# Layer 0 attention: two more pairs of probability tiles are added before TensorE sums them, this time on VectorE

## The chip, the cores and the metric

The kernel is one program that runs on all eight cores of a Trainium2 chip. The network has two images; four cores work on each, every one of them computes the attention of layer 0 for its whole image and, where it can, a quarter of the later work. The metric is the device time of the slowest core, the median over several executions. Within a core five engines run their own instruction streams and meet at semaphores: TensorE (PE, with its weight loads as PEld), VectorE (DVE), ScalarE (ACT), GpSimd (POOL) and SyncE (SP), which here only issues transfers.

## The reference, cut to what matters

Layer 0 of the network is a softmax attention over the 2304 pixels of an image, 8 heads of 32 channels, followed by a mixture of experts; layer 1 is another attention and another mixture. The change touches only the first attention:

```
q, k, v = split(einsum('oc,bchw->bohw', w_qkv, x))          # 8 heads, 32 channels, N = 2304
attn = softmax(einsum('bhdk,bhdq->bhkq', k, q) * SCALE, axis=-2)   # over the keys
out  = einsum('bhdk,bhkq->bhdq', v, attn)
```

For each query the kernel needs the sum over keys of exp(score - maximum) times v, and the sum over keys of exp(score - maximum) alone. It is the second sum, the softmax's denominator, that the change computes in another way.

## The kernel before, in words

`softmax_attention` (L589) works in 18 units: two groups of four heads, times nine blocks of 256 queries. A unit has 18 steps, one for each tile of 128 keys (the code's `kt`, 0 to 17). Everything below is written out in full, so an engine's order of work is the order in which these loops emit it.

In pass i of its loop TensorE does this: the scores of step i+2 (`scores`, L784, 16 matmuls into one of two PSUM buffers `s_ps`), one product of the running maxima of the next unit (`item`, L765, four matmuls into one of three banks `m_ps`), the sums of a pair of steps where one is due (`pair_sums`, L820), a second product, the step's own sums where it belongs to no pair (L803), its values (L796), and in some passes a third product. ScalarE turns scores into probabilities (L911, a tile `prob` of 128x1024 float32, six of them in a ring) and does odd jobs between: it scales and splits the experts' weights and multiplies one tap of a 3x3 convolution in steps 2, 4, 13 and 15. VectorE reduces every product of the maxima to its maximum (L938); TensorE may reuse a bank of `m_ps` only when VectorE has reduced what it held, three products back.

The denominator is a matmul of `prob` with ones. A step's own sums take four float32 matmuls (`sum_products`). To spare half of them, GpSimd adds `prob` of steps 0 and 1, 2 and 3, up to 10 and 11 (six pairs, L1021) into `prob2`, a ring of two, and TensorE sums the result four passes later. Steps 12 to 17 have their own sums. GpSimd's loop runs over pairs; behind the last pair of a unit (slot 5) it computes the low halves of the split weights (`remainder`, L1005, four pieces, in units 1 to 16) and up to two additions of convolution taps (`add_product`, L994). By the bounds in the code that is two additions in units 2 to 6 and 11 to 15, one in units 1, 7, 10 and 16, none in units 0, 8, 9 and 17. In unit 9 twelve small additions (`add_taps`, L980) stand ahead of the four pieces.

Of the kernel before, what the change touches and what calls it, by code (L numbers as in the profile page):

```python
# [22 lines left out]
ALU = mybir.AluOpType  # L23
# [13 lines left out]
KT = N // P  # L37
# [511 lines left out]
QUAD = P // HD  # L549
# [3 lines left out]
UNITS = GROUPS * Q_UNITS  # L553
# [28 lines left out]
def items_by(step):  # L582


    ahead = min(step + 1 + ITEM_LEAD, (step + 1) * (KT + ITEM_RAMP) // KT)
    return min(UNITS * ITEMS, ITEMS + ahead * ITEMS // KT)


def softmax_attention(core, qk_dram, v_dram, v_cm, w_tap, b_tap, out_cm, ident, row_valid_dram, experts_in, w_dram, x_sorted, share_dram):  # L589
# [9 lines left out]
    w1, w2, ln_g = experts_in  # L599
    PROBS = 6  # L600
    PACK = 8
    PAIR_STEPS = (0, 2, 4, 6, 8, 10)
    PAIR_DELAY = 4
    PAIRED = len(PAIR_STEPS)
    SPLIT_FROM = 5
    TAP_ORDER = [(0, 0), (0, -1), (0, 1)] + [(dy, dx) for dy in (-1, 1) for dx in (-1, 0, 1)]
    TAP_ROWS = 16
# [7 lines left out]
    with ExitStack() as ctx:  # L615
# [4 lines left out]
        prob = core.sb(ctx, "prob", [P, PROBS, QUAD, QB])  # L620
        prob2 = core.sb(ctx, "prob2", [P, 2, QUAD, QB])
# [16 lines left out]
        acc_ps = core.ps(ctx, "acc_ps", [P, 2 * QB])  # L638
        names = ("rows_in", "gain_in", "zero_set", "zeros_stored", "scored", "weighed",
                 "valued", "paired", "summed", "taken", "sums_packed", "inverted", "shares_in", "divided", "item_made", "item_taken", "row_ready",  # L640
                 "neg_ready", "rows_made", "tap_made", "tap_step", "tap_added", "scaled", "hi_ready", "lo_ready", "raw_in", "parts_stored")
        (rows_in, gain_in, zero_set, zeros_stored, scored, weighed,
         valued, paired, summed, taken, sums_packed, inverted, shares_in, divided, item_made, item_taken, row_ready,
         neg_ready, rows_made, tap_made, tap_step, tap_added, scaled, hi_ready, lo_ready, raw_in, parts_stored) = (core.sem(n) for n in names)
        qs_in, max_placed = ([core.sem(n) for _ in range(Q_RING)] for n in ("qs_in", "max_placed"))
        ks_in = [[core.sem("ks_in") for _ in range(QUAD)] for _ in range(GROUPS)]
        vs_in = [core.sem("vs_in") for _ in range(GROUPS)]
        rows_set, turned, last_inverted, shares_out = (core.sem(n) for n in ("rows_set", "turned", "last_inverted", "shares_out"))
        block = ctx.enter_context(core.block())

        def pairs_before(step):

            unit, kt = divmod(step, KT)
            return unit * PAIRED + sum(first <= kt for first in PAIR_STEPS)

        @block.sync
        def _(sp):
# [83 lines left out]
        @block.tensor  # L741
        def _(pe):
            def item(n):
                unit, product = items[n]
                b = unit % 2
                if n >= BANKS:

                    before, last = items[n - BANKS]
                    if last is None:
                        pe.wait_ge(neg_ready, before + 1)  # L750
                    else:
                        pe.wait_ge(item_taken, products_by[n - BANKS])
                if product is None:
                    pe.wait_ge(row_ready, unit + 1)
                    pe.matmul(m_ps[0:QUAD * Q_TILES, n % BANKS, 0:P], row_max[:, b], ident[:], start=True, stop=True).then_inc(turned, 1)
                    return
                tile, h, run = product
                if product == PRODUCTS[0]:
                    pe.wait_ge(qs_in[unit % Q_RING], 48 * (unit // Q_RING + 1))
                if unit % Q_UNITS == 0 and tile == run == 0:  # L760
                    pe.wait_ge(ks_in[unit // Q_UNITS][h], 48)
                at, size = KEY_RUNS[run]
                for quarter in range(P // HD):
                    first = tile * P + quarter * HD
                    mm = pe.matmul(m_ps[quarter * HD:(quarter + 1) * HD, n % BANKS, 0:size],  # L765
                                   qs[unit % Q_RING][0:3 * HD, h, first:first + HD],
                                   ks[unit // Q_UNITS][0:3 * HD, h, at:at + size], start=True, stop=True)
                mm.then_inc(item_made, 1)

            def scores(i):  # L770
                unit, kt = divmod(i, KT)
                if kt == 0:
                    pe.wait_ge(max_placed[unit % Q_RING], 16 * (unit // Q_RING + 1))
                    if unit % Q_UNITS == 0:
                        pe.wait_ge(vs_in[unit // Q_UNITS], 16)
                        pe.wait_ge(rows_set, Q_RING + 1 + unit // Q_UNITS + 1)
                if i >= 2:
                    pe.wait_ge(weighed, i - 1)

                for turn in range(QUAD):  # L780
                    for quarter in range(P // HD):
                        h = (quarter + turn) % QUAD
                        first = kt * P + quarter * HD
                        mm = pe.matmul(s_ps[i % 2][quarter * HD:(quarter + 1) * HD, h], ks[unit // Q_UNITS][:, h, first:first + HD],  # L784
                                       qs[unit % Q_RING][:, h], start=True, stop=True)
                mm.then_inc(scored, 1)

            def values(i):
                unit, kt = divmod(i, KT)
                if kt == 0:  # L790

                    pe.wait_ge(taken, unit)
                pe.wait_ge(weighed, i + 1)
                def value_products():
                    for h in range(QUAD):
                        mm = pe.matmul(acc_ps[h * HD:(h + 1) * HD, 0:QB], vs[unit // Q_UNITS][:, kt, h * HD:(h + 1) * HD],  # L796
                                       prob[:, i % PROBS, h], start=kt == 0, stop=kt == KT - 1)
                    return mm

                def sum_products():  # L800

                    for h in range(QUAD):
                        mm = pe.matmul(acc_ps[h * HD:(h + 1) * HD, QB:2 * QB], ones[:], prob[:, i % PROBS, h], start=False, stop=False)  # L803
                    return mm

                if kt in PAIR_STEPS or kt - 1 in PAIR_STEPS:
                    mm = value_products()
                elif kt == 0:
                    value_products()
                    mm = sum_products()  # L810
                else:
                    sum_products()
                    mm = value_products()
                mm.then_inc(valued, 1)

            def pair_sums(unit, slot):
                pair = unit * PAIRED + slot
                pe.wait_ge(paired, pair + 1)
                for h in range(QUAD):
                    mm = pe.matmul(acc_ps[h * HD:(h + 1) * HD, QB:2 * QB], ones[:], prob2[:, pair % 2, h],  # L820
                                   start=False, stop=False)
                mm.then_inc(summed, 1)

            for n in range(items_by(-1)):
                item(n)
            scores(0)
            scores(1)
            for i in range(STEPS):
                if i + 2 < STEPS:
                    scores(i + 2)  # L830
                own = list(range(items_by(i - 1), items_by(i)))
                for n in own[0:1]:
                    item(n)
                late = i % KT - PAIR_DELAY
                if late in PAIR_STEPS:
                    pair_sums(i // KT, PAIR_STEPS.index(late))
                for n in own[1:2]:
                    item(n)
                values(i)
                for n in own[2:]:  # L840
                    item(n)

        @block.scalar
        def _(act):
# [59 lines left out]
            for i in range(STEPS):  # L904
                unit, kt = divmod(i, KT)
                act.wait_ge(scored, i + 1)
                if i >= PROBS:

                    act.wait_ge(valued, i - PROBS + 1)
                    act.wait_ge(paired, pairs_before(i - PROBS))  # L910
                act.activation(prob[:, i % PROBS], s_ps[i % 2][:], ACT.Exp, scale=SCALE).then_inc(weighed, 1)  # L911
                if kt == 1 and unit:
                    take(unit - 1)
# [5 lines left out]
                if unit_in and kt in TAP_STEPS:  # L919
                    n = (unit_in - 1) * len(TAP_STEPS) + TAP_STEPS.index(kt)  # L920
# [5 lines left out]
        def _(dve):  # L926
# [23 lines left out]
            def divide_last(quarter):  # L950
# [8 lines left out]
                if quarter == 3:  # L959
                    done.then_inc(divided, 1)  # L960

            for n in range(items_by(-1)):
                item(n)
            for i in range(STEPS):
                unit, kt = divmod(i, KT)
                for n in range(items_by(i - 1), items_by(i)):
                    item(n)
                if unit and kt == 4:
                    invert(unit - 1)
            for quarter in range(4):  # L970
# [3 lines left out]
        def _(pool):  # L974
# [37 lines left out]
                pool.memset(operand, value).then_inc(rows_set, 1)  # L1012
            pool.wait_ge(rows_set, len(rows))
            pool.memset(zero[:], 0.0).then_inc(zero_set, 1)
            for pair in range(UNITS * PAIRED):
                unit, slot = divmod(pair, PAIRED)
                i = unit * KT + PAIR_STEPS[slot]
                pool.wait_ge(weighed, i + 2)
                if pair >= 2:
# [1285 lines left out]
```

## Time and profile before

| | |
|---|---|
| median of 3 runs | 1527.66 us (1519.97 to 1535.93) |
| profiled execution | 1528.28 us, its slowest core (core 7) spans 1526.5 us |
| the other cores | 1501.6 to 1514.5 us |
| busy on core 7 | PE 84%, DVE 60%, ACT 55%, POOL 52% of the span |
| layer 0 attention | from 131 to 680 us of the span |

The trace lists an instruction's start from the beginning of the span, its length, and, in brackets, how long the engine sat idle before it and what ended that. PE matmuls are pipelined: the four column groups of the array work side by side, and a row may stand for several matmuls that follow each other, so the distance from one group's start to the next is what a group costs. A float32 matmul shows as two records (x8 for four matmuls).

### The profile page before, as it was taken

To read this page: it belongs to the slowest core of one execution; us is meant where nothing else is said; L and a number is where in the kernel's file an instruction comes from. 1 tells how busy PE (TensorE), PEld (TensorE's weight loads), DVE (VectorE), ACT (ScalarE), POOL (GpSimd) and SP (SyncE) were. 2 spreads that over 40 slices of the span, in tenths; PEclk is the share of its full clock that TensorE was granted. 3 is DMA by queue.
4 is the path that set the end of the run, shared out by engine and by line. 5 is a ranking of instruction groups with operands and counts; after the bars stand their busy time and mean duration, and the time that the engine had idled before them with its cause. 6 is when DMAs were issued, how large, how long until landed. Compare 5 with 4: busy or idle time off the path is not lost. (4 is left out here: it accounts for less than half of the span.)

```text
span 1526.5 us, 50254 instructions; the slowest of 8 cores (1501.6 to 1526.5 us)
## 1 busy us (share of the span) xinstructions
PE 1277.5 (84%) x22115; PEld 1005.3 (66%) x22115; DVE 919.8 (60%) x1699; ACT 834.6 (55%) x1332; POOL 786.8 (52%) x558
## 2 busy tenths in 40 slices
PE   5868999999999999977803999999948559898788
PEld 3533588868766776754603898888836358786556
DVE  3447878777787787814612555555436736665468
ACT  3312778788688788861403556565515535554134
POOL 3043488888677987972271222222213469960154
PEclk9976999999999999998756999999976879999779
DMA  4263124322433232202463677676333841211030
GB/s 115 97 167 96 40 67 151 96 88 85 129 104 101 85 116 78 66 34 91 146 195 118 205 225 251 221 245 239 139 136 89 203 111 45 59 45 44 1 97 30
DMA packets 89295, 177.47 MB, mean 116 GB/s; under 512 B 12340, under 2 KB 68948, under 8 KB 83572
## 3 DMA queue, kind: packets, MB, share of 16 engines
q1 hardware_dynamic: 81348, 110.43, 25.3%
q0 software_dynamic: 7728, 63.82, 12.1%
q8 instruction: 174, 2.85, 0.8%
q14 instruction: 45, 0.37, 0.1%
HBM read 126.00 MB, written 48.11 MB: 114 GB/s over the span
## 5 line engine op out<-in xcount | busy, mean ns | idle before, releaser
L938 DVE TENSOR_REDUCE part_max<-m_ps 128x1 f32<-128x512 f32 (+1 forms) x720 | 417.9, 631 | 121.4 <-PE m_ps L765 119.3
L911 ACT ACTIVATE prob<-s_ps 128x1024 f32<-128x1024 f32 x324 | 330.7, 1025 | 106.6 <-PE s_ps L784 105.3
L1021 POOL TENSOR_TENSOR prob<-prob 128x1024 f32<-128x1024 f32 x108 | 256.5, 2381 | 126.8 <-ACT prob L911 102.6
L765 PE MATMUL m_ps<-ks,qs 96*32 96x512 f16 (+1 forms) x2880 | 283.3, 373 | 18.0 <-DMA ks<-qk_scratch 12.1
L784 PE MATMUL s_ps<-qs,ks 128*32 128x256 f16 x5184 | 233.1, 275 | 17.8 <-ACT prob L911 9.3
L796 PE MATMUL acc_ps<-prob,vs 128*32 128x256 f32 x2592 | 230.1, 382 | 2.1 <-issue 1.7
L784 PEld LDWEIGHTS s_ps<-qs,ks 128*32 128x32 f16 x5184 | 176.8, 97 | 63.2 <-ACT prob L911 15.5
L1150 PE MATMUL s_ps<-qs,ks 124*32 124x192 f16 x3520 | 131.6, 248 | 35.0 <-PEq L93 21.4
L1709 ACT ACTIVATE h<-h_ps,tile_bias 128x256 f32<-128x256 f32 x200 | 92.4, 462 | 109.0 <-PE h_ps L135 108.3
L1228 DVE TENSOR_SCALAR kept<-s_ps 128x768 f32<-128x768 f32 x110 | 105.2, 957 | 74.2 <-PE s_ps L1150 74.2
L765 PEld LDWEIGHTS m_ps<-ks,qs 96*32 96x32 f16 x2880 | 110.9, 97 | 56.8 <-DVE part_max L938 26.8
L1207 ACT ACTIVATE kept<-s_ps 128x768 f32<-128x768 f32 x110 | 89.3, 812 | 96.5 <-PE s_ps L1150 96.5
L1757 DVE TENSOR_TENSOR hl<-h,hh 128x256 f16<-128x256 f32 x200 | 85.0, 425 | 87.6 <-ACT hh L1714 74.8
L1150 PEld LDWEIGHTS s_ps<-qs,ks 124*32 124x32 f16 x3520 | 108.2, 97 | 44.0 <-issue 35.5
L796 PEld LDWEIGHTS acc_ps<-prob,vs 128*32 128x32 f32 x2592 | 107.0, 110 | 44.7 <-ACT taken_sb L849 6.3
L1163 PE MATMUL acc_ps<-kept,vs 128*32 128x192 f32 x1760 | 127.9, 328 | 1.4 <-issue 0.6
L1625 POOL DMA_INDIRECT w<-w_scratch,w_row x23 | 22.5, 979 | 188.6 <-PE y_ps L1689 188.1
L133 PE MATMUL h_ps<-x,w 128*128 128x256 f16 x400 | 110.3, 276 | 4.3 <-ACT h L1709 3.7
L134 PE MATMUL h_ps<-x,w 128*128 128x256 f16 x400 | 110.2, 275 | 0.0
L135 PE MATMUL h_ps<-x,w 128*128 128x256 f16 x400 | 110.1, 275 | 0.0
L1687 PE MATMUL y_ps<-w,hh 128*128 128x256 f16 x400 | 109.0, 273 | 0.0
L1689 PE MATMUL y_ps<-w,hl 128*128 128x256 f16 x400 | 109.0, 273 | 0.0
(276 smaller groups left out, 2611.2 us busy)
## 6 DMA issues: line engine op xcount, KB each, us to landing
raw<-in_L_ffn_W SPq DMA_DIRECT2D x24, 1024.0 KB, 9.9
w_scratch<-parts SPq DMA_DIRECT2D x16, 1024.0 KB, 5.4
x_sorted<-zero SPq DMA_DIRECT2D x10, 655.0 KB, 10.8
rows<-x_sorted SPq DMA_DIRECT2D x25, 262.0 KB
ks<-in_penalties SPq DMA_DIRECT2D x10, 504.0 KB
v_scratch<-v_tok SPq DMA_DIRECT2D x12, 384.0 KB, 3.5
picked<-y_rows SPq DMA_DIRECT2D x12, 384.0 KB, 7.6
w_in<-in_L_ffn_w SPq DMA_DIRECT2D x16, 256.0 KB, 3.1
```

What stands on the lines that cost most here:

```text
L133: pe.matmul(out, w_hi, x_hi, start=first, stop=False)
L134: pe.matmul(out, w_hi, x_lo, start=False, stop=False)
L135: return pe.matmul(out, w_lo, x_hi, start=False, stop=last)
L765: mm = pe.matmul(m_ps[quarter * HD:(quarter + 1) * HD, n % BANKS, 0:size], qs[unit % Q_RING][0:3 * HD, h, first:first + HD], ks[unit // Q_ ...
L784: mm = pe.matmul(s_ps[i % 2][quarter * HD:(quarter + 1) * HD, h], ks[unit // Q_UNITS][:, h, first:first + HD], qs[unit % Q_RING][:, h], st ...
L796: mm = pe.matmul(acc_ps[h * HD:(h + 1) * HD, 0:QB], vs[unit // Q_UNITS][:, kt, h * HD:(h + 1) * HD], prob[:, i % PROBS, h], start=kt == 0, ...
L911: act.activation(prob[:, i % PROBS], s_ps[i % 2][:], ACT.Exp, scale=SCALE).then_inc(weighed, 1)
L938: dve.tensor_reduce(part_max[:, b, h * Q_TILES + tile, run:run + 1], m_ps[:, n % BANKS, 0:KEY_RUNS[run][1]], AX.X, ALU.max).then_inc(item_ ...
L1021: pool.tensor_tensor(prob2[:, pair % 2], prob[:, i % PROBS], prob[:, (i + 1) % PROBS], ALU.add).then_inc(paired, 1)
L1150: mm = pe.matmul(out.rearrange("p (b t) -> p b t", b=OWN_ROWS // BAND), ks[:, g * QUAD + h, key:key + CELL], queries_of(qs[:, g * QUAD + h ...
L1163: mm = pe.matmul(acc_ps[h * HD:(h + 1) * HD, p % 2, 0:QUERIES], vs[:, row * CELLS + col, g * P + h * HD:g * P + (h + 1) * HD], kept[:, n % ...
L1687: pe.matmul(out, hh[:, b, m, tok], w2(j % W_RING, 0, m), start=m == 0, stop=False)
```

## The change

VectorE now adds steps 12 and 13, and 14 and 15, each in two halves of two heads (128x512). Steps 16 and 17 keep their own sums. In VectorE's loop both halves of a pair stand directly behind each other, between the reductions of passes 14 and 15 for the first pair and of passes 15 and 16 for the second. TensorE sums the first of these pairs in pass 16 and the second in pass 17 (three passes after step 14, not four), each behind a wait for both halves (`joined`). ScalarE waits for `joined` before it overwrites the tiles of steps 12 and later, six steps on. GpSimd's six pairs are as before; only their numbers in the ring of two `prob2` change, since a unit now has eight.

```diff
-    PAIR_STEPS = (0, 2, 4, 6, 8, 10)
-    PAIR_DELAY = 4
+    POOL_STEPS, DVE_STEPS = (0, 2, 4, 6, 8, 10), (12, 14)
+    PAIR_STEPS = POOL_STEPS + DVE_STEPS
+    PAIR_DELAY, LAST_DELAY = 4, 3
     PAIRED = len(PAIR_STEPS)
+    HALF = QUAD // 2
...
+        def last_pair(kt):
+
+            late = kt - (LAST_DELAY if kt == KT - 1 else PAIR_DELAY)
+            return PAIR_STEPS.index(late) if late in PAIR_STEPS else None
...
             def pair_sums(unit, slot):
                 pair = unit * PAIRED + slot
-                pe.wait_ge(paired, pair + 1)
+                if PAIR_STEPS[slot] in POOL_STEPS:
+                    pe.wait_ge(paired, unit * len(POOL_STEPS) + slot + 1)
+                else:
+                    pe.wait_ge(joined, 2 * (unit * len(DVE_STEPS) + slot - len(POOL_STEPS) + 1))
...
                     act.wait_ge(valued, i - PROBS + 1)
-                    act.wait_ge(paired, pairs_before(i - PROBS))
+                    act.wait_ge(paired, pairs_before(i - PROBS, POOL_STEPS))
+                    if i - PROBS >= DVE_STEPS[0]:
+                        act.wait_ge(joined, 2 * pairs_before(i - PROBS, DVE_STEPS))
...
+            def join(unit, n, half):
+                i = unit * KT + DVE_STEPS[n]
+                pair = unit * PAIRED + len(POOL_STEPS) + n
+                if half == 0:
+                    dve.wait_ge(weighed, i + 2)
+                    dve.wait_ge(summed, pair - 1)
+                heads = slice(half * HALF, (half + 1) * HALF)
+                dve.tensor_tensor(prob2[:, pair % 2, heads], prob[:, i % PROBS, heads], prob[:, (i + 1) % PROBS, heads], ALU.add
+                                  ).then_inc(joined, 1)
+
             for n in range(items_by(-1)):
                 item(n)
             for i in range(STEPS):
                 unit, kt = divmod(i, KT)
+                if kt in (DVE_STEPS[0] + 3, DVE_STEPS[1] + 2):
+                    join(unit, (kt - DVE_STEPS[0]) // 4, 1)
                 for n in range(items_by(i - 1), items_by(i)):
                     item(n)
+                if kt in (DVE_STEPS[0] + 2, DVE_STEPS[1] + 1):
+                    join(unit, kt - DVE_STEPS[0] - 2, 0)
```

TensorE's order in passes 16 and 17 of a unit (here unit 1; `s_ps` are scores, `m_ps` the maxima of the next unit, `acc_ps` from ones a sum, `acc_ps` from vs the values). Before:

```order
L784 MATMUL s_ps<-qs,ks 32x256 x16
L765 MATMUL m_ps<-ks,qs 32x512 x8
L803 MATMUL acc_ps<-prob,ones 32x256 x4
L796 MATMUL acc_ps<-prob,vs 32x256 x4
L784 MATMUL s_ps<-qs,ks 32x256 x16
L765 MATMUL m_ps<-ks,qs 32x512 x4
L765 MATMUL m_ps<-ks,qs 32x256 x4
L803 MATMUL acc_ps<-prob,ones 32x256 x4
L796 MATMUL acc_ps<-prob,vs 32x256 x4
```

And with the change:

```order
L792 MATMUL s_ps<-qs,ks 32x256 x16
L773 MATMUL m_ps<-ks,qs 32x512 x4
L831 MATMUL acc_ps<-prob_121,ones 32x256 x4
L773 MATMUL m_ps<-ks,qs 32x512 x4
L811 MATMUL acc_ps<-prob,ones 32x256 x4
L804 MATMUL acc_ps<-prob,vs 32x256 x4
L792 MATMUL s_ps<-qs,ks 32x256 x16
L773 MATMUL m_ps<-ks,qs 32x512 x4
L831 MATMUL acc_ps<-prob_121,ones 32x256 x4
L773 MATMUL m_ps<-ks,qs 32x256 x4
L811 MATMUL acc_ps<-prob,ones 32x256 x4
L804 MATMUL acc_ps<-prob,vs 32x256 x4
```

The pair's sums (L831) have entered both passes, right behind the first product of the maxima, while the own sums (L803 before) have left passes 12 to 15.

VectorE's order from pass 12 of a unit to pass 4 of the next. Before:

```order
L934 TENSOR_SCALAR neg_max<-m_ps 8x128
L938 TENSOR_REDUCE part_max<-m_ps 128x1 x24
L948 RECIPROCAL packed<-packed 32x32
```

And with the change:

```order
L947 TENSOR_SCALAR neg_max<-m_ps 8x128
L951 TENSOR_REDUCE part_max<-m_ps 128x1 x6
L982 TENSOR_TENSOR prob_121<-prob 128x512 x2
L951 TENSOR_REDUCE part_max<-m_ps 128x1 x2
L982 TENSOR_TENSOR prob_121<-prob 128x512 x2
L951 TENSOR_REDUCE part_max<-m_ps 128x1 x16
L961 RECIPROCAL packed<-packed 32x32
```

Six reductions run up to the end of pass 14, the first pair follows, then the two reductions of pass 15, then the second pair, and only then the reductions of pass 16.

## Rows read from the trace of the kernel before

**Rows 1.** The profile's page: the span, and busy time of the engines.
```profile
span 1526.5 us, 50254 instructions; the slowest of 8 cores (1501.6 to 1526.5 us)
PE 1277.5 (84%) x22115; PEld 1005.3 (66%) x22115; DVE 919.8 (60%) x1699; ACT 834.6 (55%) x1332; POOL 786.8 (52%) x558
```

**Rows 2.** Busy time by stretch (PE, PEld, DVE, ACT, POOL, granted clock, DMA), two units' worth.
```profile
core 7: us, PE busy (x) PEld busy (x) DVE busy (x) ACT busy (x) POOL busy (x), PEclk, DMA share, GB/s
589.00:650.00 61.00, 59.62 (x1420) 43.34 (x1416) 49.27 (x91) 49.76 (x59) 53.67 (x32) 1.00 0.25 80
```

**Rows 3.** Groups of instructions, 131 to 680 us: count, busy us, mean ns, idle before.
```profile
L938 DVE TENSOR_REDUCE part_max<-m_ps 128x1 f32<-128x512 f32 (+1 forms) x680 | 396.0, 632 | 109.8 <-PE m_ps L765 107.7
L1021 POOL TENSOR_TENSOR prob<-prob 128x1024 f32<-128x1024 f32 x108 | 256.5, 2381 | 126.8 <-ACT prob L911 102.6 <-PE acc_ps L820 24.0
L994 POOL TENSOR_TENSOR tap_sum<-tap_sum,product 128x752 f32<-128x752 f32 (+1 forms) x48 | 86.8, 1819 | 0.0
L803 PE MATMUL acc_ps<-prob,ones 128*32 128x256 f32 x864 | 81.9, 379 | 0.0
```

**Rows 4.** The waits inside the stage, 131 to 680 us: total us, times, longest.
```profile
ACT prob L911 <- PE s_ps L784: 105.3, 144, 3.1
PE s_ps L784 <- ACT prob L911: 9.3, 6, 1.9
```

**Rows 5.** Timeline of TensorE, unit 14: pass 12 starts at 591.31, 0 at 602.31.
```profile
591.31 0.61 PE L784 MATMUL s_ps<-qs,ks 128*32 128x256 f16 x16
...
594.92 0.68 PE L784 MATMUL s_ps<-qs,ks 128*32 128x256 f16 x15
...
595.58 0.79 PE L820 MATMUL acc_ps<-prob,ones 128*32 128x256 f32 x8
...
596.23 0.79 PE L803 MATMUL acc_ps<-prob,ones 128*32 128x256 f32 x8
596.66 0.78 PE L796 MATMUL acc_ps<-prob,vs 128*32 128x256 f32 x8
...
597.31 0.68 PE L784 MATMUL s_ps<-qs,ks 128*32 128x256 f16 x15
...
598.94 0.68 PE L784 MATMUL s_ps<-qs,ks 128*32 128x256 f16 x15
...
602.31 0.68 PE L784 MATMUL s_ps<-qs,ks 128*32 128x256 f16 x15
```

**Rows 6.** Timeline of VectorE, the same passes.
```profile
597.73 1.62 DVE L938 TENSOR_REDUCE part_max<-m_ps 128x1 f32<-128x512 f32 x3 [0.39 <-PE m_ps L765]
600.01 1.29 DVE L938 TENSOR_REDUCE part_max<-m_ps 128x1 f32<-128x512 f32 x2 [0.67 <-PE m_ps L765]
```

**Rows 7.** Timeline of GpSimd, the same passes.
```profile
591.93 4.54 POOL L1005 TENSOR_TENSOR parts<-raw,parts 128x512 f16<-128x512 f32 x4
596.43 3.55 POOL L994 TENSOR_TENSOR tap_sum<-tap_sum,product 128x752 f32<-128x752 f32 x2
602.63 2.37 POOL L1021 TENSOR_TENSOR prob<-prob 128x1024 f32<-128x1024 f32 x1 [2.65 <-ACT prob L911]
```

**Rows 8.** Line 261: VectorE's 128x512 with two inputs in SBUF, ns min/median/max.
```profile
L261 DVE TENSOR_TENSOR wv<-stage,wv x2: 684/684/685, 42.1 to 43.8; 128x512 f16<-128x512 f32 x2
```

**Rows 9.** Timeline of VectorE near the span's end.
```profile
1478.70 0.46 DVE L1928 TENSOR_TENSOR weighed<-h,spread 128x288 f32<-128x288 f32 x1
...
1481.01 1.11 DVE L1928 TENSOR_TENSOR weighed<-h,spread 128x288 f32<-128x288 f32 x1
1482.04 1.41 DVE L1913 TENSOR_TENSOR hl<-weighed,hh 128x288 f16<-128x288 f32 x1
```

**Rows 10.** Timeline of GpSimd, the same stretch.
```profile
1480.55 1.25 POOL L128 TENSOR_TENSOR w2s<-w_in,ones 128x512 f16<-128x512 f32 x1
1481.88 1.25 POOL L1824 TENSOR_TENSOR w1s<-w_in,w1s 128x512 f16<-128x512 f32 x1
1483.10 1.38 POOL L1825 TENSOR_TENSOR w2s<-w_in,w2s 128x512 f16<-128x512 f32 x1
```

**Rows 11.** Timeline of TensorE in unit 5, behind a gap.
```profile
297.56 0.39 PE L765 MATMUL m_ps<-ks,qs 96*32 96x512 f16 x4 [2.13 <-issue]
```

**Rows 12.** Busy time by stretch, as Rows 2, a microsecond behind that gap.
```profile
299.00:300.00 1.00, 1.00 (x18) 0.68 (x14) 0.02 (x2) 0.43 (x1) 1.00 (x1) 0.50 0.06 20
```

More of the change, by code:

```diff
@@ L640, in softmax_attention @@
                  "valued", "paired", "summed", "taken", "sums_packed", "inverted", "shares_in", "divided", "item_made", "item_taken", "row_ready",
-                 "neg_ready", "rows_made", "tap_made", "tap_step", "tap_added", "scaled", "hi_ready", "lo_ready", "raw_in", "parts_stored")
+                 "neg_ready", "rows_made", "tap_made", "tap_step", "tap_added", "scaled", "hi_ready", "lo_ready", "raw_in", "parts_stored",
+                 "joined")
         (rows_in, gain_in, zero_set, zeros_stored, scored, weighed,
          valued, paired, summed, taken, sums_packed, inverted, shares_in, divided, item_made, item_taken, row_ready,
-         neg_ready, rows_made, tap_made, tap_step, tap_added, scaled, hi_ready, lo_ready, raw_in, parts_stored) = (core.sem(n) for n in names)
+         neg_ready, rows_made, tap_made, tap_step, tap_added, scaled, hi_ready, lo_ready, raw_in, parts_stored, joined) = (core.sem(n) for n in names)
         qs_in, max_placed = ([core.sem(n) for _ in range(Q_RING)] for n in ("qs_in", "max_placed"))
@@ L649, in softmax_attention, with pairs_before @@
         block = ctx.enter_context(core.block())
-        def pairs_before(step):
+        def pairs_before(step, steps):
             unit, kt = divmod(step, KT)
-            return unit * PAIRED + sum(first <= kt for first in PAIR_STEPS)
+            return unit * len(steps) + sum(first <= kt for first in steps)
+        def last_pair(kt):
+            late = kt - (LAST_DELAY if kt == KT - 1 else PAIR_DELAY)
+            return PAIR_STEPS.index(late) if late in PAIR_STEPS else None
         @block.sync
@@ L833, in _ @@
                     item(n)
-                late = i % KT - PAIR_DELAY
-                if late in PAIR_STEPS:
-                    pair_sums(i // KT, PAIR_STEPS.index(late))
+                slot = last_pair(i % KT)
+                if slot is not None:
+                    pair_sums(i // KT, slot)
                 for n in own[1:2]:
@@ L1014, in _ @@
             pool.memset(zero[:], 0.0).then_inc(zero_set, 1)
-            for pair in range(UNITS * PAIRED):
-                unit, slot = divmod(pair, PAIRED)
+            for n in range(UNITS * len(POOL_STEPS)):
+                unit, slot = divmod(n, len(POOL_STEPS))
+                pair = unit * PAIRED + slot
                 i = unit * KT + PAIR_STEPS[slot]
```

## The prediction

> **What bounds the kernel now.** I read the page first, then the stage's busy time by stretches, its groups and waits, and last one unit's timelines, engine by engine. TensorE is busy 84% of the span [rows 1], and in the changed stage 59.6 of 61 us at a granted clock of 1.00, the upper of its two levels [rows 2]. VectorE has 49.3, ScalarE 49.8, GpSimd 53.7 of the same 61 us: none is idle for long. In the waits, ScalarE waits 105 us for scores, TensorE 9 us for ScalarE [rows 4], VectorE 108 us for products of the maxima [rows 3]. So TensorE sets the pace, and what it sheds is gained if nobody else then makes it wait.
>
> The unit to follow is unit 14. Its pass 12 starts at 591.31, and I count from there: pass 14 at 3.61, 15 at 6.00, 16 at 7.63, the next unit at 11.00 [rows 5]. VectorE reduces the last product of pass 14 from 6.42 on (597.73) [rows 6]. GpSimd is busy with the weights' pieces from 0.62 to 5.12 and with two tap additions from 5.12 to 8.67; then it has nothing for 2.65 us [rows 7].
>
> **The change on TensorE.** Own sums of four steps go (16 matmuls), sums of two pairs come (8). A group of four costs the distance from the sums' start to the values' start, 596.23 to 596.66: 0.43 us [rows 5]. Two groups less are 0.86 us a unit, 18 units 15.5 us, 1.0% of the time: the most this change can give. By passes: 12 to 15 lose 0.43 each, 16 and 17 gain 0.43 each. With nobody late pass 14 would start at 2.75, pass 15 at 4.71, pass 16 at 5.91, the next unit at 10.14. The pair's sums stand 0.66 us into a pass (594.92 to 595.58, the same place in pass 14) [rows 5], so TensorE asks for the first joined pair at 6.57.
>
> **The change on VectorE.** Four halves a unit. Undisturbed, a half costs 0.68 us [rows 8], back to back 0.66. VectorE reaches the first half when the last product of pass 14 is reduced: that reduction starts three shed groups earlier, at 6.42 - 1.29 = 5.13, and takes 0.62, so the half starts at 5.75. Undisturbed both halves end at 7.10. TensorE, there at 6.57, waits 0.55 with the semaphore's way. Then come the two reductions of pass 15 (1.0 us) and the second pair, to 9.4. TensorE reaches that pair's sums at 5.91 + 0.55 + 2.17 + 0.66 = 9.29 (pass 16, 598.94 to the next, is 1.74 long and gets 0.43 more; the two passes to 602.31 are 3.37) and waits 0.1; its next product needs the bank of pass 16's first, which VectorE reduces only behind the second pair: 0.15. Sum: 0.8 of waits against 0.86 of work. **Even undisturbed the change gives nothing**: TensorE waits at the new place for what it shed.
>
> **What GpSimd adds to it.** A half has both inputs in SBUF, as GpSimd's additions have. At the span's end such operations meet: VectorE's 128x288 takes 0.46 with GpSimd idle, 1.11 and 1.41 while GpSimd works, each ending some 0.32 behind the end of the GpSimd instruction that ran when it began (1483.45 behind 1481.88 + 1.25 = 1483.13) [rows 9, 10]. GpSimd's next one starts at 1483.10 and is stretched too. The two alternate, instruction by instruction. So of a half's 0.68, 0.13 lies under the wait, and 0.55 behind GpSimd's end.
>
> Unit 14 again. The first half starts at 5.75 in the first tap addition (5.12 to 6.90) and ends at 7.45. The second addition has its turn: 1.78 us by [rows 7], to 9.2, and the second half ends at 9.75. TensorE, waiting since 6.57, goes on at 9.8: 3.2 us. The reductions of pass 15 take VectorE to 10.75, the second pair, GpSimd now out of work, to 12.1. TensorE starts pass 17 at 11.3, waits 0.15 at its pair's sums (11.96) and 0.15 for the bank. The next unit starts at 13.65 instead of 11.00: **2.65 us lost in this unit**. The other passes of a unit are unchanged, and nothing there makes this good, since TensorE bounds them too.
>
> The Trainium skill (SBUF — State Buffer, Who interferes with whom) has the shared port as an exclusive lock held for the whole instruction, the other fully blocked. Taken so, a disturbed half would run its full length behind GpSimd's end, 0.13 later each, 0.27 a unit and some 3 us over ten such units; the rows above show part of it overlapped, and I take the rows.
>
> By the number of tap additions behind slot 5:
> - two (units 2 to 6, 11 to 15): with the start of the first addition up to a microsecond later than in unit 14, the same ledger gives 2.5 to 3.1. Ten by 2.7: 27 us.
> - one (units 1, 7, 10): the first half waits for it, the second is free; both end near 8.4, a wait of 1.9 and 0.3 later, less 0.86: 1.3. Three: 4 us.
> - unit 9, small additions and then the weights' pieces until past 11 us: every half waits, 2.3.
> - units 0 and 8, no addition: about 0, for unit 0, which has more products, up to 1.
> - units 16 and 17 have no products left to reduce; ScalarE's 1.02 a step is close behind TensorE there: -0.8 together.
> Sum: 32 to 33 us.
>
> **Other edits.** ScalarE's new wait (`joined`, six steps on) holds the tile of step 0 of the next unit until 9.8, when TensorE stands too; it then needs 1.02 and is done before its scores' buffer is asked for: 0, hidden by the wait just counted. GpSimd's queue: delayed 0.55 a disturbed half, about 1 us, against its 2.65 us of idle time behind the additions [rows 7]: 0; without that cover the pairs' sums in pass 4 would come late by as much. The ring of `prob2`: pair 0 of a unit now waits for the sums of pass 16, but its probabilities come later than that anyway: 0. The other engines' transfers don't move.
>
> **The clock.** A wait of 3.2 us leaves TensorE empty. In unit 5 a gap of 2.13 us [rows 11] was followed by a stretch at a granted clock of 0.50, the lower level, 1.2 GHz [rows 12]; other gaps of this kind in the stage were not. Between none of ten and all ten: if 3.4 us at half speed lose at most 1.7 us each, 0 to 17 us. I take 2 to 3 us, since behind the wait VectorE is late as well and covers part.
>
> **Sum.** 1528.28 of the profiled execution (0.6 above the median, which I neglect) + 32.5 + 2.5 = 1563.
>
> **Rivals.**
> 1. *No collision in this stage*: the halves fall beside GpSimd's work without waiting, or TensorE's wait is what the undisturbed ledger says. For it: the rows of the collision are of another stage, with other sizes. Against: the same two engines, the same operand kinds, and [rows 7] shows GpSimd busy exactly then. It gives 1528, between 1520 and 1541. Chance 0.20.
> 2. *Not slower but faster, the full gain*: the halves are early enough for TensorE. It decides at the first pair's sums, 6.57: both halves must be done by then, so the first must start at 5.2 or before, where the ledger has it at 5.75. Were VectorE's reductions some 0.6 us ahead (its reduction then not behind the last product of pass 14), TensorE would keep 0.86 a unit: 1528.3 - 15.5 = 1513. Chance 0.07.
> 3. *Worse than counted*: the clock falls behind most of the ten long waits (+15), or GpSimd, late, holds up the next unit's pairs (+1 a unit). 1580 to 1600. Chance 0.13.
> 4. That the change doesn't do what it says is excluded by the instruction orders: the own sums are gone from four passes.
>
> **How the numbers follow.** The forecast, 1543 to 1580 with 1563 its middle, has chance 0.60. About 1%, 15 us, is what a measurement of this kernel can tell from no change. Slower by more: forecast and rival 3, 0.73. Within: rival 1 and most of rival 2, 0.23. Faster by more: only the far end of rival 2, since the most that can be shed is 1.0%: 0.04. The range reaches from rival 1 to the worst of the forecast, 1522 to 1582, and leaves out rival 2 and most of rival 3.
>
> **What would show it.** In the changed profile: TensorE's idle time before the pair's sums of VectorE's halves, about 3 us in units with two tap additions, 2 with one, under 1 in units 0 and 8; VectorE's 128x512 additions of 0.68 us where GpSimd is idle and 1.7 to 2.3 where it works; pass 12 and 13 shorter by 0.43 each; a unit of 32 to 33 us on the average instead of 30.3, and no change outside the stage. It is wrong if the halves all take about 0.7 beside a busy GpSimd, or if TensorE does not stand at these sums.

## The result, and the profile after

| | before | with the change |
|---|---|---|
| median of 10 runs each, side by side | 1525.64 us | 1580.24 us |
| ratio, 95% interval | | 1.0367 (1.0326 to 1.0408) |
| span of the profiled execution (slowest core, 7 in both) | 1526.5 us | 1572.4 us |
| spans of the other cores | 1501.6 to 1514.5 us | 1553.3 to 1568.9 us |

The change makes the kernel slower by 3.7%, which is 56 us of the median before (the two medians differ by 54.6 us). A chip now and then runs one half of its cores at a lower clock for a whole execution; ratios here, and the medians given for the experiments, are of the undisturbed executions alone.

The page of the changed kernel, span and engines:

```profile
span 1572.4 us, 50093 instructions; the slowest of 8 cores (1553.3 to 1572.4 us)
PE 1286.9 (82%) x21827; PEld 962.3 (61%) x21827; DVE 1015.6 (65%) x1771; ACT 833.0 (53%) x1332; POOL 786.6 (50%) x558
```

TensorE has 288 records less than in [rows 1] (144 float32 matmuls). VectorE has 72 instructions and 96 us more, where 72 times 0.68 is 49: the rest is time in which an addition had begun and did not move. The stage's groups of instructions (count, busy us, mean ns, idle before) say which, and its waits (total us, times, longest) who felt it:

```profile
L982 DVE TENSOR_TENSOR prob<-prob 128x512 f32<-128x512 f32 x72 | 100.6, 1438 | 12.6 <-PE acc_ps L831 12.6
L831 PE MATMUL acc_ps<-prob,ones 128*32 128x256 f32 x1152 | 99.4, 401 | 52.7 <-DVE prob L982 52.6
```
```profile
ACT prob L924 <- DVE prob L982: 58.3, 16, 6.4
PE acc_ps L831 <- DVE prob L982: 52.6, 16, 6.0
PE s_ps L792 <- issue: 1.0, 1, 1.0
PE m_ps L773 <- issue: 0.4, 1, 0.4
```

In [rows 4] TensorE waited 9 us for ScalarE, and for no other engine nearly as long; now it stands 52.6 us at the sums of VectorE's pairs, and ScalarE stands beside it for the tile it may not overwrite.

Two units show how. A unit has four halves, in VectorE's order; "the ledger" is the prediction's reckoning of unit 14. First unit 14 itself: the timelines of VectorE and of GpSimd (start, length) where its first half meets the tap additions. Pass 12 starts at 629.83.

```profile
635.56 1.74 DVE L982 TENSOR_TENSOR prob<-prob 128x512 f32<-128x512 f32 x1
637.22 2.26 DVE L982 TENSOR_TENSOR prob<-prob 128x512 f32<-128x512 f32 x1
```
```profile
634.95 1.79 POOL L1021 TENSOR_TENSOR tap_sum<-tap_sum,product 128x752 f32<-128x752 f32 x1
636.71 2.23 POOL L1021 TENSOR_TENSOR tap_sum<-tap_sum,product 128x752 f32<-128x752 f32 x1
```

The first tap addition ends at 636.74, the first half 0.56 later at 637.30; the second at 638.94, the second half 0.54 later at 639.48. They alternate, as in [rows 9, 10]. The first half starts 5.73 behind pass 12 (5.75 in the ledger), the second ends at 9.65 (9.75). TensorE then:

```profile
639.53 0.64 PE L831 MATMUL acc_ps<-prob,ones 128*32 128x256 f32 x8 [2.79 <-DVE prob L982]
```

Now unit 3 (pass 12 at 257.44), with as much work on GpSimd, but its tap additions a microsecond later (the first starts 6.15 behind pass 12, not 5.12):

```profile
263.17 4.50 DVE L982 TENSOR_TENSOR prob<-prob 128x512 f32<-128x512 f32 x1
267.59 0.68 DVE L982 TENSOR_TENSOR prob<-prob 128x512 f32<-128x512 f32 x1
```
```profile
262.47 1.18 POOL L1032 TENSOR_TENSOR parts<-raw,parts 128x512 f16<-128x512 f32 x1
263.59 1.79 POOL L1021 TENSOR_TENSOR tap_sum<-tap_sum,product 128x752 f32<-128x752 f32 x1
265.33 1.78 POOL L1021 TENSOR_TENSOR tap_sum<-tap_sum,product 128x752 f32<-128x752 f32 x1
```

Here the half begins in the last weights' piece, which ends at 263.65, and is let in neither there nor at 265.38, between the tap additions, but only when GpSimd has nothing left: 267.11, and 0.56 later it ends. GpSimd's additions are not stretched at all. Over all eight cores 76 of 144 first halves took more than 3.5 us; in units 1 to 16 a first half averages 3.56 us, the other three 0.89, 0.70 and 0.72. In unit 9 on core 7 one took 6.55 us: it began in a small addition and was let in only behind the six further GpSimd instructions of the queue. Core 6 did otherwise in the same unit. VectorE and GpSimd where the half begins, core 7 and then core 6:

```profile
461.80 6.55 DVE L982 TENSOR_TENSOR prob<-prob 128x512 f32<-128x512 f32 x1
461.68 0.59 POOL L1007 TENSOR_TENSOR out_cm<-out_cm,tap_sum 128x192 f32<-128x192 f32 x1
```
```profile
458.79 1.02 DVE L982 TENSOR_TENSOR prob<-prob 128x512 f32<-128x512 f32 x1
458.67 0.59 POOL L1007 TENSOR_TENSOR out_cm<-out_cm,tap_sum 128x192 f32<-128x192 f32 x1
```

On all eight cores this half begins 0.11 to 0.12 us into such an addition; on three (0, 5, 6) it was let in at the first boundary, on five behind the whole queue.

The third part is the clock. Busy time by stretches (columns as in [rows 2]): in unit 3 behind TensorE's wait, and the whole stage, with the change and then before:

```profile
core 7: us, PE busy (x) PEld busy (x) DVE busy (x) ACT busy (x) POOL busy (x), PEclk, DMA share, GB/s
269.00:270.00 1.00, 1.00 (x15) 0.46 (x10) 1.00 (x3) 0.41 (x1) 0.00 (x0) 0.50 1.15 210
142.00:730.00 588.00, 524.53 (x11864) 352.38 (x11858) 499.92 (x799) 428.35 (x519) 427.03 (x248) 0.96 0.26 80
```
```profile
142.00:680.00 538.00, 516.97 (x12138) 397.71 (x12126) 403.92 (x727) 429.30 (x519) 426.23 (x248) 1.00 0.28 88
```

TensorE comes back and, at once or about 1 us later, runs at a granted clock of 0.50, as in [rows 12]. Within the stage core 7 spent 3.4 us at that level before (behind the gap of [rows 11]) and 51.2 us now, in stretches of 3.4 and once 6.8: behind the new waits of the ten units with two tap additions, of unit 9 and of unit 16, and twice behind an early gap such as that of [rows 11].

Passes measured from one start of scores to the next, core 7. Passes 12 to 17, summed over the 18 units, last 64.7 us longer than before; passes 0 to 11 last 15.4 us shorter; 49.3 us together, and the rest of the span is 3.4 us shorter.

### The profile page after: what moved, and what is told of

Same layout as the page of the kernel before. It is cut to its first block and busy times, and to the rows that moved or that the text cites. A ratio compares the mean times of both kernels' runs of the same rounds, so it can differ in the third digit from the quotient of the medians.

```text
span 1572.4 us, 50093 instructions; the slowest of 8 cores (1553.3 to 1572.4 us)
## 1 busy us (share of the span) xinstructions
PE 1286.9 (82%) x21827; PEld 962.3 (61%) x21827; DVE 1015.6 (65%) x1771; ACT 833.0 (53%) x1332; POOL 786.6 (50%) x558
## 5 line engine op out<-in xcount | busy, mean ns | idle before, releaser
L773 PE MATMUL m_ps<-ks,qs 96*32 96x512 f16 (+1 forms) x2880 | 268.4, 378 | 15.1 <-DMA ks<-qk_scratch 11.6
L792 PE MATMUL s_ps<-qs,ks 128*32 128x256 f16 x5184 | 216.8, 279 | 12.1 <-ACT prob L924 8.5
L804 PE MATMUL acc_ps<-prob,vs 128*32 128x256 f32 x2592 | 217.4, 393 | 0.3 <-ACT taken_sb L860 0.3
L792 PEld LDWEIGHTS s_ps<-qs,ks 128*32 128x32 f16 x5184 | 156.7, 99 | 76.4 <-ACT prob L924 14.7
L831 PE MATMUL acc_ps<-prob,ones 128*32 128x256 f32 x1152 | 99.4, 401 | 52.7 <-DVE prob L982 52.6
L773 PEld LDWEIGHTS m_ps<-ks,qs 96*32 96x32 f16 x2880 | 92.1, 98 | 66.4 <-DVE part_max L951 33.1
L804 PEld LDWEIGHTS acc_ps<-prob,vs 128*32 128x32 f32 x2592 | 89.4, 113 | 54.2 <-issue 6.4
```

## The experiments

All are edits of `softmax_attention`. Passes are those of the slowest core's profile (of core 7 in the last two) and of a typical unit.

**TensorE's part alone.**

```diff
-                if kt in PAIR_STEPS or kt - 1 in PAIR_STEPS:
+                if kt in PAIR_STEPS or kt - 1 in PAIR_STEPS or kt in (12, 13, 14, 15):
...
+                if i % KT in (16, 17):
+                    for h in range(QUAD):
+                        pe.matmul(acc_ps[h * HD:(h + 1) * HD, QB:2 * QB], ones[:], prob[:, (i - 2) % PROBS, h],
+                                  start=False, stop=False)
```

> The kernel before, with TensorE's part of the change alone: the own sums of steps 12 to 15 are left out, and passes 16 and 17 sum the tiles of steps 14 and 15 in place of the two joined pairs, without any addition on VectorE (so steps 12 and 13 are missing from the denominator). If two groups of four are worth 0.86 us a unit on the engine that sets the pace: 15 us less than the kernel before, about 1512 us, passes 12 to 15 shorter by 0.43 each and 16 and 17 longer by 0.43. If another engine is close behind TensorE, less than 8 us.

1514.5 and 1514.8 us, two executions, against 1528.5 for the kernel before beside it (no interval from two). Passes 12 to 17: 1.55, 1.20, 1.96, 1.20, 2.17, 2.07 in the typical unit, against 1.98, 1.63, 2.39, 1.63, 1.74, 1.63: every one as reckoned, 0.85 shorter a unit. The medians are 14 us apart where about 15 were expected. The first term of the sum holds, and so does its ground: nobody else is close behind TensorE here.

**The changed kernel without GpSimd's work at this place, and its control.**

```diff
-                run = slice(quarter * W_RUN // 4, (quarter + 1) * W_RUN // 4)
+                run = slice(quarter * W_RUN // 4, (quarter + 1) * W_RUN // 4 if n == 0 else quarter * W_RUN // 4 + 8)
...
+                if n % 4 in (2, 3):
+                    sums = sums[:, 0:1]
+                    pool.tensor_tensor(sums, sums, product[:, at % 2, 0:1, x0:x1], ALU.add).then_inc(tap_step, 1)
+                    return
```

> The changed kernel with GpSimd's work behind its sixth pair nearly taken away: the low halves of the split weights from the second unit on only for 8 columns a piece, the last two tap additions of a unit only for one row. Port theory: every half takes 0.68 us, the wait before the first joined pair's sums falls from 3.2 to 5.0 us to about 0.5, as in units 0 and 8 of the changed kernel, TensorE's clock stays at its upper level, and the time is within 8 us of the same kernel without the change (e3). Throughput theory (VectorE is simply too full at this place): the halves already take 0.68 and the wait stays above 2 us, the time above 1560.

> The kernel before with the same small pieces on GpSimd, the control of e2. TensorE bounds the stage, so GpSimd's work should not matter: within 5 us of the kernel before. If GpSimd's load holds up the kernel before as well, it is faster by more than 8 us.

With the change 1513.9 us, 0.992 (0.988 to 0.997) of the kernel before; the control 1521.7 us, 0.996 (0.993 to 1.000). So without GpSimd's queue the change is no loss. By the medians it is a gain of some 0.5% or 8 us over the control, but the two intervals overlap, and 0.21 us a unit (below) would be 4 us. The halves take 0.68 everywhere but in units 9, 16 and 17, where GpSimd still has longer work. The halves (ns min/median/max), and the waits of TensorE at the pairs in the same view as above, core 0:

```profile
L982 DVE TENSOR_TENSOR prob<-prob x72: 674/682/2204, 163.9 to 669.4; 128x512 f32<-128x512 f32 x72
PE acc_ps L831 <- DVE prob L982: 3.4, 12, 1.6
```

52.6 us have become 3.4. Pass 16 lasts 2.70 and pass 17 2.18, a unit's passes 12 to 17 together 0.21 less than before (the undisturbed ledger had 0.06 less). The throughput theory, that VectorE is simply too full, falls. The granted clock did fall in the stage, three times for 3.4 us (units 1, 2 and 5), each time behind a gap in the early passes and never behind a pair. The control is not quite without effect: passes 12 to 17 of a typical unit are unchanged, what it gains lies in irregular waits of passes 0 to 5.

**GpSimd drains between its instructions.** All work is done; GpSimd only waits for its own last instruction.

```diff
                 pool.wait_ge(hi_ready, 4 * n + quarter + 1)
+                pool.wait_ge(lo_ready, 4 * n + quarter)
...
                 pool.wait_ge(tap_made, at + 1)
+                if n % 4 == 2 and tile * Q_UNITS + n // 4 + 1 <= PREPARED:
+                    pool.wait_ge(lo_ready, 4 * (tile * Q_UNITS + n // 4 + 1))
+                if n % 4 == 3:
+                    pool.wait_ge(tap_step, tile * (TAP_CHUNKS - TAP_PARTS) + n - TAP_PARTS)
```

> The changed kernel, in which GpSimd waits for the end of its own previous piece before it starts the next one (behind the sixth pair). All work is done. In the changed kernel a first half of VectorE that meets a queue of GpSimd instructions takes 4.5 us, until the queue is empty, in most units, and 1.7 in others. If that is so because GpSimd's next instruction already stands at the port when the present one ends, a gap between them lets VectorE in at the first boundary: first halves of 1.0 to 1.8 us in all units, about 1 to 2.5 us a unit less in units 2 to 6 and 11 to 15, 1555 to 1568 us. If admission is a matter of order alone, nothing changes: 1575 to 1585.

1555.5 us from three executions, 1.018 (1.010 to 1.027) of the kernel before; the changed kernel's interval is 1.033 to 1.041, some 25 us more. No first half on any core takes more than 3.5 us, where 76 did. Outside units 9 and 16 every half that met a GpSimd instruction, on all cores 104 first and 179 later ones, stood for one instruction and no more; in the changed kernel 73 first halves there stood for two or three. (Unit 9's small additions have no such wait, nor has the first weights' piece behind a pair's addition, where unit 16's first half begins; in unit 9 first halves still stood for up to five.) Unit 3 again (pass 12 at 257.70), VectorE and then GpSimd:

```profile
263.43 0.93 DVE L982 TENSOR_TENSOR prob<-prob 128x512 f32<-128x512 f32 x1
264.28 2.27 DVE L982 TENSOR_TENSOR prob<-prob 128x512 f32<-128x512 f32 x1
```
```profile
262.65 1.17 POOL L1037 TENSOR_TENSOR parts<-raw,parts 128x512 f16<-128x512 f32 x1
263.94 2.05 POOL L1025 TENSOR_TENSOR tap_sum<-tap_sum,product 128x752 f32<-128x752 f32 x1
266.13 2.07 POOL L1025 TENSOR_TENSOR tap_sum<-tap_sum,product 128x752 f32<-128x752 f32 x1
```

The piece ends at 263.82, GpSimd's next begins 0.12 later, where in the changed kernel it began 0.06 before that end, and VectorE is through at 264.36, at the first boundary; the next addition is stretched from 1.79 to 2.05, and the second half waits for it in turn. Now the two alternate, as the prediction took it, and the time is near the prediction's: 27 us above the kernel before it, where the prediction had 35. Part of that nearness is luck: passes 12 to 17 are 37.8 us longer than before (the changed kernel's 64.7), and the early passes some 11 us shorter, which the prediction did not have.

**GpSimd yields.** Tap additions come only behind all four halves of the unit, and in unit 9 the weights' pieces too.

```diff
                 if slot == 5 and 1 <= unit <= PREPARED:
+                    if unit == Q_UNITS:
+                        pool.wait_ge(joined, 4 * (unit + 1))
                     for quarter in range(4):
...
                 if slot == 5:
+                    pool.wait_ge(joined, 4 * (unit + 1))
                     for n in (made + 2, made + 3):
```

> The changed kernel with all its work, in which GpSimd starts the tap additions behind its sixth pair only when VectorE has done all four halves of the unit (in unit 9 it holds back the weights' pieces so, and a unit's tap additions come up to 4 us later than before). Port theory: the halves no longer meet a queue, the first takes 0.7 to 1.2 us and the others 0.68, and the wait before the first joined pair falls to about 0.5 to 1 us; since GpSimd then starts the next unit's pairs later by up to 2 us, some of its weights' pieces may still meet the first half. Time within 12 us of the kernel before, 1520 to 1545. If the loss is not the port's, or GpSimd is too full to be held back, it stays above 1555.

1534.3 us, 1.006 (1.002 to 1.010) of the kernel before: all work done, and nearly the whole loss gone. The first half averages 1.29 us, the others 0.68 to 0.69. The halves of the slowest core (ns min/median/max):

```profile
L982 DVE TENSOR_TENSOR prob<-prob x72: 676/682/6164, 162.4 to 683.4; 128x512 f32<-128x512 f32 x72
```

What stays is GpSimd's debt, as expected: the tap additions start later, in some units the weights' pieces then run into the next unit's first half, in unit 16 for 6.2 us on the slowest core, and unit 9 still loses 1.2.

**One pair on VectorE instead of two**, summed in pass 17.

```diff
-    POOL_STEPS, DVE_STEPS = (0, 2, 4, 6, 8, 10), (12, 14)
-    PAIR_DELAY, LAST_DELAY = 4, 3
+    POOL_STEPS, DVE_STEPS = (0, 2, 4, 6, 8, 10), (12,)
+    PAIR_DELAY, LAST_DELAY = 4, 5
...
-            return PAIR_STEPS.index(late) if late in PAIR_STEPS else None
+            return PAIR_STEPS.index(late) if late in PAIR_STEPS and kt != KT - 2 else None
...
-                if kt in (DVE_STEPS[0] + 3, DVE_STEPS[1] + 2):
+                if kt == DVE_STEPS[0] + 3:
...
-                if kt in (DVE_STEPS[0] + 2, DVE_STEPS[1] + 1):
+                if kt == DVE_STEPS[0] + 2:
```

> The changed kernel with one pair on VectorE instead of two, steps 12 and 13; steps 14 to 17 keep their own sums, and the pair is summed in pass 17, one pass later than in the changed kernel. TensorE sheds one group a unit (0.43 us, 7.7 us in all) and asks for the pair some 2.5 us later (9.6 us behind the start of pass 12, not 6.6). Where the first half is admitted only when GpSimd's queue is empty, at 9.7 and later, the second ends at 10.9: a wait of about 1.3 us in units with two tap additions and none elsewhere. Reductions of the maxima come late behind the halves and hold up TensorE by the bank as well. Port theory: 1530 to 1550, between the kernel before and the changed one.

Missed: 1573.2 and 1575.6 us (no interval from two), against 1526.1 of the kernel before: about as slow as with two pairs, though the sum is asked for late. TensorE's waits on core 3, its slowest:

```profile
PEld m_ps L773 <- DVE part_max L951: 58.1, 61, 6.1
ACT prob L924 <- DVE prob L982: 50.7, 15, 6.2
PE m_ps L773 <- DVE part_max L951: 41.9, 18, 5.7
```

The wait has moved from the joined sums to the banks of the maxima: behind a half that stands, VectorE's reductions stand too, and TensorE is three products ahead at most, so the deadline of the sum hardly matters.

**One pair, and GpSimd yields** (both edits together, `2 * (unit + 1)`).

> One pair on VectorE, summed in pass 17 as in e6, and GpSimd starts the tap additions (in unit 9 the weights' pieces) only when VectorE has done both halves. Then no half meets a queue but for the rest of one weights' piece, VectorE's 1.36 us find room, and TensorE keeps the 0.43 us a unit: passes 12 and 13 shorter by 0.43, 17 longer by 0.43, no wait before the joined pair, 5 to 8 us less than the kernel before, 1514 to 1525 against a before of 1520 to 1530. If GpSimd's later start of the taps is felt in its pairs, about no change.

1521.7 us, 0.996 (0.992 to 1.000). Passes 12 and 13 are shorter by 0.43 and pass 17 longer by 0.43, but pass 16 lasts 2.16, not 1.74: the bank again, since both reductions of pass 15 come behind both halves. Passes 12 to 17 add up to what they were: the time lies in the expected range, but the 0.43 us a unit that were to put it there were not kept.

**The same with the halves apart**: the second half behind the reductions of pass 15.

```diff
-                if kt == DVE_STEPS[0] + 3:
-                    join(unit, (kt - DVE_STEPS[0]) // 4, 1)
                 for n in range(items_by(i - 1), items_by(i)):
                     item(n)
                 if kt == DVE_STEPS[0] + 2:
                     join(unit, kt - DVE_STEPS[0] - 2, 0)
+                if kt == DVE_STEPS[0] + 3:
+                    join(unit, (kt - DVE_STEPS[0]) // 4, 1)
```

> As e7 (one pair on VectorE, summed in pass 17, GpSimd's tap additions behind both halves), but the two halves stand apart in VectorE's order: the first behind the reductions of pass 14, the second behind those of pass 15. In e7 TensorE sheds 0.43 us a unit and waits 0.43 us in pass 16 for a bank of the maxima, since both reductions of pass 15 come behind both halves. If that bank is the whole of the wait, it goes here: pass 16 at 1.74 us, pass 17 at 2.07, a unit's passes 12 to 17 together 0.43 us shorter than before, 7 us less than the kernel before in all, 1512 to 1522 against a before of 1520 to 1530. If the tap additions, another 1.4 us later, push GpSimd's pieces into the halves, no gain over e7.

Pass 16 is at 1.74 and 17 at 2.07 in units 1 to 15 but for 9 (2.81 and 2.07), passes 12 to 17 of a typical unit together 0.42 shorter: the bank was the whole wait. In the time it can't be told: 1521.6 us, 0.997 (0.992 to 1.003). Seven microseconds are under what these runs resolve, and passes 0 to 11 of core 7 sum to 350 us before, 341 in the run ahead and 350 here: their irregular waits differ by more than what is looked for. Neither version with one pair is shown to beat the kernel before.

## Why the prediction was right or wrong

The direction and the place were right, and so was the mechanism as far as it goes: halves that do not move while GpSimd works, and TensorE standing at their sums. How long a half stands was not. 1580.2 lies in the range of 1522 to 1582, near its upper end, just past the 1580 where the forecast ended and rival 3 (chance 0.13) began; 1563 was 17 us short of it. That it lies inside at all owes something to luck, since a gain that nobody had counted made up for part of two costs that were too small. By steps:

- **TensorE sheds 0.86 a unit.** Measured 0.85 in the run with TensorE's part alone, pass by pass as stated.
- **VectorE's start of the first half.** 5.75 in the ledger, 5.73 in the trace, in every unit from 1 to 15. The price of an undisturbed half, 0.68, holds [rows 8].
- **Undisturbed, nothing is gained.** The wait in pass 16 is 0.53 (2.70 against 2.17), in pass 17 0.12: 0.65 against the 0.8 counted, so 0.21 a unit stays. Right in kind, 0.15 too pessimistic. Without GpSimd's queue the change would be worth a little: 0.21 us a unit, 4 us in all, or the 0.5% of the medians.
- **The collision, unit 14.** Both halves as reckoned: ended at 9.65 against 9.75, TensorE on again at 9.70 against 9.8. A half ends 0.55 behind GpSimd's end, as taken from the rows.
- **"The two alternate, instruction by instruction": this step failed.** It is so in units 5 and 14 of core 7. In units 2, 3, 4, 6, 7, 11, 12, 13 and 15 the half passed two or three GpSimd instructions and was let in when the queue was empty; in those with two tap additions TensorE goes on at 10.9 instead of 9.8. Unit 9 lost 7.6 us instead of 2.3, and unit 16 lost 5.0 where I had none (its first half stood 7.1 us). The rows of the span's end had shown only the other kind. The run in which GpSimd drains puts a number on it: it takes away 27 of 65 us in passes 12 to 17, clock included.
- **The clock: mis-sized.** I took 2.5 us from a bound of 0 to 17. In unit 14, where the waits were as reckoned, the next unit starts at 14.98 instead of 13.65: 1.3 us that I put down to the clock, since TensorE runs the rest of passes 16 and 17 at 0.50. The new waits brought 13 stretches of 3.4 us (44.4 us), so about 17 us by this unit's price (an estimate). One half of what I called the worse rival, the clock falling behind most waits, happened in every unit with two tap additions; I had given it 0.13 because one gap of 2.13 us in [rows 11] had been followed by it and others not. The new waits there are 2.8 to 4.1 us long. Where GpSimd drains they are 1.7 to 2.8 us, and the clock fell behind five of the ten: the shortest of these was 1.98 us, while one of 2.70 was not followed, so the length alone does not tell.
- **"The other passes are unchanged": wrong, and to the good.** Passes 0 to 11 came out 15.4 us shorter. TensorE's waits that the trace puts down to "issue" (nothing that the profile shows) fell from 11.1 us in the stage to 1.4, the last two rows of the waits shown with the result. Before:

```profile
PE s_ps L784 <- issue: 6.2, 6, 1.6
PE m_ps L765 <- issue: 3.2, 2, 2.1
PE acc_ps L796 <- issue: 1.7, 3, 1.1
```

  All of them lie in the first passes of a unit, such as [rows 11]. The other runs agree: 2.2 us where GpSimd drains and 1.5 with one pair, the other two runs that hold TensorE up in pass 16 for long, and 4.9 to 11.3 us in those that do not. What these waits are for stays open. In the longest, transfers run (a DMA share of 1.01 over 295.50 to 297.50), in others few do (0.19 in one of 1.63 us in unit 2).
- **ScalarE's wait.** Stated and seen: 58 us, 52 of them while TensorE stands at the same halves; TensorE's own waits for ScalarE did not grow (8.5 us, 9.3 before).
- The Trainium skill (SBUF — State Buffer, Who interferes with whom) has it that whoever starts first holds the shared port for the whole instruction and the other blocks. The traces agree that a half does not move while GpSimd's instruction runs (on core 7 0.93 to 7.13 us instead of 0.68), and that the reductions, whose one input is in PSUM, are not touched: 0.631 us with the change, 0.632 before. They differ in the length: 0.13 of the half is overlapped, as [rows 9] had shown. Like that sentence, my rows priced one instruction of the other engine; the runs show that the price can be its whole queue.

The errors had both signs: passes 12 to 17 cost 64.7 us where 35 were counted, queue and clock together, and 15.4 came back in the early passes, without which the time would have been near 1596, outside the range (an estimate).

## What to carry to other kernels

An engine that is 75% busy is no free resource if what it is given cannot move while another works: look at what GpSimd has queued at that moment, and price an added VectorE instruction with two SBUF inputs up to the end of the whole queue, not of one instruction. A producer that is only three buffers ahead is stopped by any instruction ahead of its consumer's, so moving the deadline of the added work's own result later did not help; putting it where the consumer has slack, in pieces, and having GpSimd wait for it took the wait away, though no version here is shown to beat the kernel before. And a new wait of 3 us on TensorE cost more than itself, because TensorE then ran at half its clock for 3.4 us.

## What the runs showed of the hardware that was not expected

- VectorE's addition with two SBUF inputs, started while GpSimd runs back-to-back additions, is admitted either at the first boundary between two of them or only when GpSimd has nothing left: 1.74 us and 4.50 us in units 14 and 3, 6.55 us in unit 9 (six boundaries passed). What decides it stays open. Neither the kind of GpSimd instruction nor the phase of the start decides it alone: in unit 9 the half began 0.11 to 0.12 us into the same small addition on all eight cores, and took 1.02 or 1.03 us on three and 6.55 or 6.56 on five. GpSimd's records overlap by 0.03 to 0.1 us when it runs back to back; with a wait on its own last instruction, a gap of 0.12 us, VectorE was admitted at the first boundary in all 283 cases outside units 9 and 16.
- Once they alternate, GpSimd pays too: its tap addition takes 2.05 to 2.23 us instead of 1.79.
- TensorE's waits of 2.8 to 4.1 us in the ten units with two tap additions were each followed, on core 7, by 3.4 us at a granted clock of 0.50; those of 1.6, 2.3 and 1.2 us in units 1, 7 and 10 were not; where GpSimd drains, five of ten waits of 1.7 to 2.8 us were. The passes after one lost about 1.3 us in unit 14.
- With TensorE held up in pass 16, 10 of 11 us of its "issue" waits in later passes were gone; why stays open.
